# Query rows transposed on TensorE, and half of the gate/up weight rounded beside the first five row pairs

**Trace summary.** One profiled execution on the slowest core, in us unless ns is written; L12 is line 12 of the kernel. 1 busy time (PEld: TensorE's weight loads), 2 busy tenths in 40 slices (PEclk: granted clock), 3 DMA queues, 4 the chain that ended last, 5 costly groups with the idle time before them and its releaser, 6 DMA issues.

```text
span 2073.6 us, 26338 instructions; the slowest of 8 cores (2023.5 to 2073.6 us)
## 1 busy us (share of the span) xinstructions
PE 1670.6 (81%) x7296; PEld 724.5 (35%) x7296; DVE 1173.3 (57%) x1441; ACT 742.0 (36%) x1196; POOL 906.4 (44%) x692
## 2 busy tenths in 40 slices
PE   2346454355867899999999999999977999999998
PEld 0112121122323344444444444444433444444443
DVE  2256567346776366666778777776643333434333
ACT  4345344333451266664445544555410000000000
POOL 2346458344433046675777888876642000000000
PEclk9668777677888999999999999999988999999999
DMA  9989898554756435643444443431497575675671
GB/s 233 221 237 253 181 237 242 170 193 123 245 182 213 133 111 139 147 114 73 110 110 110 110 110 110 110 89 52 111 266 181 132 142 140 155 147 145 146 157 65
DMA packets 317710, 318.61 MB, mean 154 GB/s; under 512 B 211832, under 2 KB 259328, under 8 KB 310528
## 3 DMA queue, kind: packets, MB, share of 16 engines
q1 hardware_dynamic: 292224, 237.23, 44.2%
q10 hardware_dynamic: 25344, 79.70, 14.9%
HBM read 187.90 MB, written 78.65 MB: 129 GB/s over the span
## 4 chain that ended last, share of the span: by engine, by line
PE 40%; DMA 20%; DVE 10%; issue 10%; SPq 9%; POOL 6%; ACT 4%; DVEq 0%; ACTq 0%; POOLq 0%
PE P L1270 22%; PE P L1332 12%; SPq L529 5%; DMA hqT<-hq_d 4%; DMA xnTr<-xnT_d 3%; PE P L1233 3%; DMA xi_d<-xi 2%; PE P L1340 2%; DMA wt_d<-small 2%; DMA wcst<-wk 2%; DMA hq_d<-hq 1%; DMA wq<-wq 1%; POOL hq L1187 1%; POOL xn L1125 1%; SPq L298 1%
## 5 line engine op out<-in xcount | busy, mean ns | idle before, releaser
L1270 PE MATMUL P<-Wall,Sg 128*128 128x512 fp8e4 x2048 | 464.5, 379 | 4.3 <-DVE G L971 3.6
L1270 PE MATMUL P<-Wall,xiT 128*128 128x512 fp8e4 x1536 | 359.2, 382 | 34.7 <-ACT U L689 30.6
L1173 POOL TENSOR_TENSOR hbuf<-hbuf,G 128x512 f32<-128x512 f32 x192 | 249.9, 1305 | 263.9 <-ACT G L693 261.5
L1270 PEld LDWEIGHTS P<-Wall,Sg 128*128 128x128 f16 x2048 | 199.1, 98 | 250.3 <-issue 15.1
L689 ACT COPY U<-P 128x512 f32<-128x512 f32 x384 | 217.1, 586 | 192.1 <-PE P L1270 148.9
L1332 PE MATMUL P<-WD,Sd 128*128 128x512 fp8e4 x1024 | 236.9, 385 | 11.8 <-ACT V L771 7.9
L1270 PEld LDWEIGHTS P<-Wall,xiT 128*128 128x128 f16 x1536 | 149.6, 98 | 223.4 <-issue 49.0
L1233 PE MATMUL P<-Wq,xnTr 128*128 128x512 bf16 x512 | 149.3, 457 | 88.1 <-DMA xnTr<-xn 88.1
L771 ACT COPY V<-P 128x512 f32<-128x512 f32 x48 | 28.1, 586 | 507.8 <-PE P L1332 500.1
L693 ACT ACTIVATE G<-G,late 128x512 f32<-128x512 f32 x192 | 139.2, 725 | 190.9 <-DVE G L971 190.7
L1332 PE MATMUL P<-WD,hqT 128*128 128x512 fp8e4 x768 | 178.0, 390 | 21.4 <-DMA hqT<-hq_d 20.6
(11 more groups left out here) (92 smaller groups left out, 1925.5 us busy)
## 6 DMA issues: line engine op xcount, KB each, us to landing
hq_d<-hq SPq DMA_DIRECT2D x128, 256.0 KB, 2.7
xbuf<-x SPq DMA_DIRECT2D x32, 512.0 KB, 11.3
sst<-wg ACTq DMA_DIRECT2D x32, 512.0 KB, 8.5
sst<-wu ACTq DMA_DIRECT2D x32, 512.0 KB, 9.1
qst<-wg SPq DMA_DIRECT2D x16, 1024.0 KB, 10.2
qst<-wu SPq DMA_DIRECT2D x16, 1024.0 KB, 7.0
dsum<-wd ACTq DMA_DIRECT2D x32, 512.0 KB, 5.4
dst<-wd SPq DMA_DIRECT2D x16, 1024.0 KB, 7.9
```

The costliest lines, as they stand in the source:

```text
L1173: m.up(g.tensor_tensor(h, h, gt, ALU.mult))
L1270: last = te.matmul(ps, lhs[kb], wslot(w, c, kb, s), start=(fresh and kb == 0), stop=(kb == 3), skip_group_check=True)
```

**Starting point.**

| what | before |
|---|---|
| time, median of 3 | 2058.89 us (2057.24 to 2147.41) |
| profiled execution, its own time | 2075.14 us |
| its span, slowest core | 2073.6 us |
| spans of the 8 cores | 2023.5 to 2073.6 us |
| PE / PEld busy | 1670.6 / 724.5 us |
| DVE / ACT / POOL busy | 1173.3 / 742.0 / 906.4 us |
| DMA moved | 318.61 MB, mean 154 GB/s |

**Computes.**

```
xn = layernorm(x)
query, key_, value = xn @ Wq, xn @ Wk, xn @ Wv
gq = sum(query * softmax(query / 32), axis=1)
p  = gq[:, None, :] * key_
gk = sum(p * softmax(p / 32), axis=1)
attn = query + (gk[:, None, :] * value) @ Wr
act_quant(x)    = round(127 x / max|x| by row), clipped
weight_quant(w) = clip(round(w / mean|w|), -1, 1) * mean|w|
h = silu(act_quant(xn) @ wq(w_gate).T) * (act_quant(xn) @ wq(w_up).T)     # 4096 wide
y = x + attn + act_quant(h) @ wq(w_down).T
```

**Modification.** Three things. In the query pass TensorE turns the tiles with an identity matrix into the halves of P2, and ScalarE copies them out; the query products have P0 and P1 left. ScalarE issues the loads of the transposed rows for the key passes, and fewer weight sums stand in a round. Gate/up visits the first five pairs twice, at first with chunks 0 and 1 and then with 2 and 3, so the 16 quads of chunks 2 and 3 are rounded beside the first ten units; the h of these units is spilled to memory and read back. J takes the bf16 query weight that is in SBUF, and not a second read of it.

```diff
+NA = 5
+VISITS = [(p, (0, 1)) for p in range(NA)] + [(p, (2, 3)) for p in range(NA)] + [(p, (0, 1, 2, 3)) for p in range(NA, NP)]
+UNITS = [(p, c, v) for v, (p, cs) in enumerate(VISITS) for c in cs]
+ROUND_UNIT = [NS + 2 * (k // 4 + 1) + (k % 4) // 2 for k in range(4 * (NA - 1))]
+ROUND_UNIT += [k + 4 for k in range(4 * (NA - 1), 4 * NP)]
-QUADS = [(w, c, kb) for w in range(2) for c in range(4) for kb in range(4)]
-QUAD_STEP = ([11, 12, 13, 14, 15, 15] + [16, 16, 17, 17, 18, 18, 19, 20, 21, 21]
-             + [22, 23, 24, 25, 25, 26, 27, 28, 29, 29, 30, 31] + [32, 33, 34, 35])
+QUADS = [(w, c, kb) for w in range(2) for c in range(2) for kb in range(4)]
+QUADS += [(w, c, kb) for c in (2, 3) for w in range(2) for kb in range(4)]
+QUAD_STEP = [16, 17, 18, 19, 20, 21, 22, 23, 27, 28, 28, 29, 29, 30, 31, 31]
+QUAD_UNIT = {16: 0, 17: 0, 18: 1, 19: 1, 20: 2, 21: 2, 22: 3, 23: 4, 24: 4, 25: 5, 26: 6, 27: 6, 28: 7, 29: 8, 30: 8,
+             31: 9}
-GSUM = {r: 3 for r in range(-1, 9)}
-USUM = {r: 3 for r in range(10, 20)}
+GSUM = {r: 2 for r in range(-1, 15)}
+USUM = {r: 3 for r in range(15, 26)}
...
+    PT = [P[2][:, i * 512:(i + 1) * 512].bitcast(BF16) for i in range(2)]
+    def pq(i):
+        return P[i % 2 if i < NT else i % 3]
...
 # sync_prog
-            def turn_x(t):
-                xn_turned[t % 2].up(sp.dma_start_transpose(
-                    out=xnTr[t % 8].rearrange("p (k n) -> p k n", k=8), in_=xn16[t % 2]), 16)
-            def load_wq(j):
-                wq_loaded[j % 2].up(sp.dma_start(out=wq32[j % 2], in_=wq_h[(j % 8) * 128:(j % 8 + 1) * 128, :]), 16)
+            def spill(u):
+                for m in (m11, m22, m12, m21):
+                    sp.wait_ge(m.h, u + 1)
+                h_spilled[u % 2].up(sp.dma_start(out=h_d[u], in_=hbuf[H_SLOT[u]]), 16)
+            def load_back(k):
+                p, c = k // 2, k % 2
+                sp.wait_ge(h_spilled[c].h, 16 * (p + 1))
+                h_free(sp, H_OF[("old", p, c)])
+                h_back[c].up(sp.dma_start(out=hbuf[H_SLOT[H_OF[("old", p, c)]]], in_=h_d[2 * p + c]), 16)
...
 # scalar_prog
+            def load_xk(t):
+                a.wait_ge(qk_done.h, NT - 7 + t if t < 4 else NT + t - 3)
+                a.wait_ge(xnT_stored[t % 2].h, 16 * ((24 + t) // 2 + 1 if t < 4 else 16))
+                xk_loaded[t % 4].up(a.dma_start(out=xnTr[t % 4], in_=xnT_d[t]), 16)
             def expo(i):
...
+                if NT - 4 <= i < 2 * NT - 4:
+                    load_xk(i - NT + 4)
+            def keep_xnT(t):
+                a.wait_ge(xn_turned.h, t + 1)
...
+                xnT_done.up(a.copy(xnTr[t % 8], PT[t % 2]))
...
 # vector_prog
-                j_added.up(v.tensor_tensor(J16[j % 2], P[(64 + j) % 3], wq32[j % 2], ALU.add))
+                j_added.up(v.scalar_tensor_tensor(J16[j % 2], Wq16[j % 8], 32.0, P[(64 + j) % 3], ALU.mult, ALU.add))
...
             combine(0)
             for u in range(NU):
-                p, c = u // 4, u % 4
+                p, c, vi = UNITS[u]
...
+                for n in range(16, 32):
+                    if QUAD_UNIT[n] == u - 1:
+                        quad_t(n)
...
-                if c == 2 and p + 1 < NP:
-                    combine(p + 1)
+                if u == V_LAST[vi] - 1 and vi + 1 < len(VISITS):
+                    combine(vi + 1)
...
 # gpsimd_prog, gate/up
                 gated(u, m11, si11, ad11, G11, 0, 0)
+                for n in range(16, 32):
+                    if QUAD_UNIT[n] == u:
+                        quad(n)
...
+                todo = [k for k in range(4 * NP) if ROUND_UNIT[k] == u]
+                for k in todo[:1]:
+                    round_h(k)
                 gated(u, m22, si22, ad22, G22, 1, 1)
+                for k in todo[1:]:
+                    round_h(k)
...
 # tensor_prog
+            def turn(t):
+                te.wait_ge(xn16_done.h, t + 1)
+                if t >= 2:
+                    te.wait_ge(xnT_done.h, t - 1)
+                for k in range(8):
+                    last = te.transpose(PT[t % 2][:, k * 128:(k + 1) * 128], xn16[t % 2][:, k * 128:(k + 1) * 128],
+                                        ident[:])
+                xn_turned.up(last)
+            turn(0)
+            turn(1)
+            for i in range(64):
+                t = i % NT
+                if i + 2 < NT:
+                    turn(i + 2)
+                if 2 <= i < NT + 2:
+                    sums(i - 2)
...
+                at(te, w2_done, prev + 1)
```

More of the change, by code:

```diff
@@ new lines @@
+V_FIRST = [min(u for u in range(NU) if UNITS[u][2] == v) for v in range(len(VISITS))]
+V_LAST = [max(u for u in range(NU) if UNITS[u][2] == v) for v in range(len(VISITS))]
+FIRST_USE = [min(u for u in range(NU) if UNITS[u][1] == c) for c in range(4)]
+NS = 2 * NA
+H_USES = [("new", u) for u in range(NS)]
+for _p in range(NA):
+    H_USES += [("new", NS + 2 * _p), ("new", NS + 2 * _p + 1), ("old", _p, 0), ("old", _p, 1)]
+H_USES += [("new", u) for u in range(2 * NS, NU)]
+H_SLOT = [j % 4 for j in range(NS)] + [j % 5 for j in range(NS, len(H_USES))]
@@ new lines @@
+H_OF = {use: j for j, use in enumerate(H_USES)}
+ROUNDS = []
+for _p in range(NA):
+    ROUNDS += [(_p, 2, H_OF[("new", NS + 2 * _p)]), (_p, 3, H_OF[("new", NS + 2 * _p + 1)]),
+               (_p, 0, H_OF[("old", _p, 0)]), (_p, 1, H_OF[("old", _p, 1)])]
+for _p in range(NA, NP):
+    ROUNDS += [(_p, c, H_OF[("new", 4 * _p + c)]) for c in range(4)]
+ROUND_UNIT = [NS + 2 * (k // 4 + 1) + (k % 4) // 2 for k in range(4 * (NA - 1))]
+ROUND_UNIT += [k + 4 for k in range(4 * (NA - 1), 4 * NP)]
+ROUND_OF = {h: k for k, (_, _, h) in enumerate(ROUNDS)}
@@ L236, in build_nc @@
         vr_cast = sig("vr_cast")
-        qd_loaded = sigs("qd_loaded", 3)
+        qd_loaded = sigs("qd_loaded", 9)
         qp1 = sig("quad_scaled")
@@ L382, in sync_prog @@
                     load_wc(9 + 2 * r)
-                if r == 9:
+                if r == 15:
                     spread_total(0)
-                for n in range(32):
+                    load_quad(0)
+                    load_quad(1)
+            nvr = 0
+            for r in range(16, 32):
+                if r == 25:
+                    turn_gk(0)
+                if r == 26:
+                    spread_total(1)
+                for n in range(2, 16):
                     if QUAD_STEP[n] == r + 1:
                         load_quad(n)
[L388 to L405, removed]
-            def load_wq(j):
[L409 to L412, removed]
-                wq_loaded[j % 2].up(sp.dma_start(out=wq32[j % 2], in_=wq_h[(j % 8) * 128:(j % 8 + 1) * 128, :]), 16)
+                for _ in range(2 if r == 16 else VR.get(r, 0)):
+                    if nvr < 16:
+                        load_vr(nvr)
+                        nvr += 1
+            load_quad(16)
+            load_quad(17)
             def store_j(j):
@@ L456, in load_wd @@
                 wd_loaded[i].up(sp.dma_start(out=WD[q][:], in_=wd_d[q]), 16)
+            nback = 0
             for u in range(NU):
-                p, c = u // 4, u % 4
[L460 to L463, removed]
+                p, c, vi = UNITS[u]
+                if u == V_FIRST[vi] and vi + 1 < len(VISITS):
+                    load_xiT(sp, vi + 1)
+                if 1 <= u <= NS:
+                    spill(u - 1)
+                for n in range(20, 32):
+                    if max(0, QUAD_UNIT[n] - 1) == u:
+                        load_quad(n)
+                if c == 1 and 7 <= p:
+                    n = 2 * (p - 7)
                     if n:
@@ L480, in sync_prog @@
                     load_wd(2, 5)
[L481 to L484, removed]
+                for k in range(4 * NP):
+                    if ROUND_UNIT[k] == u:
+                        store_hq(2 * k)
+                        store_hq(2 * k + 1)
+                if u == 28:
                     spread_total(2)
@@ L529, in load_hT, with h_free, load_xiT @@
                 hT_loaded[p % 2].up(sp.dma_start_transpose(out=out, in_=hq_d[rows(t), :]), 16)
-        def load_xiT(sp, p):
-            if p == 0:
+        def h_free(eng, h):
+            prev = max([g for g in range(h) if H_SLOT[g] == H_SLOT[h]], default=-1)
+            if prev < 0 and H_SLOT[h] < 4:
+                return
+            if prev < 0:
+                eng.wait_ge(qp3.h, 32)
+                eng.wait_ge(qt1.h, 32)
+                return
+            if prev in ROUND_OF:
+                eng.wait_ge(hq_done.h, 2 * ROUND_OF[prev] + 2)
+            else:
+                eng.wait_ge(h_spilled[prev % 2].h, 16 * (prev // 2 + 1))
+                eng.wait_ge(h_max.h, prev + 1)
+        def load_xiT(sp, vi):
+            p = VISITS[vi][0]
+            if vi == 0:
                 sp.wait_ge(j_done.h, 8)
-            if p >= 2:
-                sp.wait_ge(p3.h, 8 * (p - 1))
-            if p == 0:
                 for i in range(2):
                     sp.wait_ge(xi_stored[i].h, 16 * NTB)
+            if vi >= 2:
```

(161 more changed lines are left out.)

328 lines of the change are left out of this document (133 added, 195 removed).

**Predicted.** Prediction: TensorE not the limit up to 628 us, DMA at 0.94 in the query pass; VectorE paces the first ten gate/up units. 2059 - 48 - 80 - 10 + 25 + 12 + 3 = 1961 us, range 1915 to 2012.

**After the run.** The edit cost 5.6% of the run time.

| what | before | after |
|---|---|---|
| median | 2065.8 us (4 runs) | 2179.57 us (2168.73 to 2188.94) |
| ratio, 95% interval | 1 | 1.0564 [1.0482, 1.0645] |
| profiled execution, its span | 2075.14, 2073.6 us | 2188.94, 2187.4 us |

The change makes the kernel 5.6% slower, where 1961 us had been forecast. The medians are over all runs of a kernel; the ratios leave out runs in which the cores of one die ran longer at a lower granted clock.

What follows compares the result with a forecast made beforehand.

Steps and rivals of the forecast that it cites:

- Query pass: Query pass: 32 transposing transfers leave the DMA queues, chain of 15 to 16 us through two PSUM buffers; 345 to about 297, minus 48.
- not the limit: Up to 628 us: TensorE does not bound the kernel, busy 163 of 345 us in query pass, 153 of 283 in key passes.
- Key passes: Key passes: transposed-row loads move from SyncE to ScalarE, three tiles ahead, ending 87 us of waits; six quads fewer; minus 80.
- J: Stage J, between key passes and gate/up: it loses its weight loads, minus 10 us.
- Units 0 to 9 of gate/up: First ten gate/up units: sixteen quads and doubled combining make VectorE the pace at 14.5 us a unit, plus 25 us.
- Units 12 to 19: Gate/up units 12 to 19: GpSimd does three gatings and two roundings of h, 13.0 us; plus 12 us.
- From unit 20 on: Late in the kernel: the later, tighter end of the down weight costs plus 3 us.
- The way to the slower side that was named: Query pass gain lost to longer two-buffer chain, key passes 25 us less, first twenty units 16 us; near 2075 us, no separate chance.

**Why the prediction was wrong.**

The kernel was forecast at 1961 us, 98 less than before, and took 2179.57 us, 5.6% more [1.0482, 1.0645]. The main cause is the program order in the query pass. The change puts the eight transposes of the tile two ahead in front of a query product on TensorE, and the copy of a turned row in front of the exponential on ScalarE. That row comes late from GpSimd, so both engines wait for it with work behind it that is ready, and a round of two tiles takes 23.9 us. With both orders turned round and the same work, transfers and two PSUM buffers, the last query matmul starts at 292 us and not at 398, and the kernel takes 2078.23 us. So 101 us come from there, where the whole loss is 114 us (2179.57 against 2065.8). The kernel is then level with the kernel before (1.0047 [1.0009, 1.0086]) and not faster, for gate/up eats what the passes give: its first unit comes 105 us sooner than in the kernel before, and from there to the mark of unit 63 it takes 107 us longer. In the changed kernel that stretch is 94 us longer.

Step by step:

- Query pass, 345 to 297 us by transfers taken out and a chain of 15 to 16 us a round. This is the step that failed. It moved to 398 us. The forecast added up the chain of maximum, exponential and weighting, and gave the transposes and their copies no term at all, as TensorE was "not the limit"; it did not ask what would stand behind them in the order of TensorE and ScalarE while GpSimd's row is not there. In the waits of the changed kernel they hold TensorE 170 us between 80 and 540 us. The Trainium skill says in "TensorE: Matmul & The Clock Gate", under "LDWEIGHTS — get the stationary operand into the array", that weight loads may be pulled ahead but matmuls stay in program order. The trace agrees: the product of 16 matmuls at 209.31 us starts only after the transposes at 207.65, with its PSUM free since 197.8. The size of the term was sound for the work alone, since with both orders turned round most rounds take 15.6 to 17.5 us and the pass 292 us, beside the 297 forecast.
- Key passes, 80 us less, as the row loads leave SyncE's queue. The mechanism was right: the wait of 87 us for these loads is gone. The size was off by half, 41 us. The change also moved a weight mean that comes back from memory into this stretch: VectorE waits 40.7 us in it for two of them, where before only one, 9.6 us, stood there. The first wait, 23.4 us, holds all behind it in VectorE's order, and TensorE stands still for 24.7 us with it. The forecast had no term for this; taking the wait away was not tried.
- J, 10 us less without its weight loads: 16 us, and the 27 us of VectorE's waits for them are gone.
- Units 0 to 9 of gate/up, 25 us more for VectorE's quad steps. Right in direction, 54 us in size (121 to 175). VectorE is busy 15.2 us a unit, close to the 14.5 of the forecast, but the unit takes 17.5: busy time was taken for the length of a unit. The three VectorE steps of a quad were put at 3.43 us and took 4.48 (1440 + 1644 + 1399 ns), as more of them now run beside GpSimd's. With VectorE's steps cut to 32 columns the units take 135 us and the kernel 2140.37; with GpSimd's cap cut to 64 columns 152 us and 2162.64. So VectorE's steps are the larger part, and the two engines' parts aren't separate, since the cap makes VectorE's steps slower. With the quad steps of VectorE and ScalarE moved to the end of the unit, VectorE's last two steps took 25 us less, and yet the ten units took 168 us: the steps stood ahead of a sum that ScalarE waits for, and TensorE waits for the copies behind it in ScalarE's order.
- Units 12 to 19, 12 us more for GpSimd: 14 us over units 10 to 19. The size came out by luck: its working had GpSimd busy 13.0 us a unit, which against units of 12.1 us gives 7 us over eight units and not 12, and seven of these eight units took 13.8 us or more.
- From unit 20 on, 3 us. The forecast passed over that the steps of the down weight had also been moved within a unit. Units 20 to 63 took 26 us more. With these steps back at their old places they took 561 us on the slowest core and the kernel 2159.06 us; over the eight cores the medians are 558 us before, 591 after the change and 566 with the steps put back, so 25 of 32 us are the placement.
- The last stage, behind the mark of unit 63, was 24 us longer. In the experiments, none of which touched it, it is 548 to 568 us, around the 552 of the kernel before. Over the eight cores the medians are 547 us before and 559 after, and within the changed kernel's one execution it runs from 543 to 576. So part of the 24 us is the scatter of the slowest core, and what part is the change's stays open.

The way to the slower side that was named (the chain through two buffers eats the pass's gain) pointed at the right stage and the wrong mechanism, and its 2075 us were 105 short of the time.

**What to carry to other kernels.**

When work moves from a queue of its own onto an engine, look up what produces its operand and how late, and then what stands behind it in that engine's order; a cheap operation whose input is late costs its whole wait to everything behind. Put such work behind the operations whose operands are ready, on the engine that does it and on the one that takes its output away. Busy time that is moved beside a stage in which another engine is full can cost more than its sum: here 25 us were forecast from VectorE's busy time and the ten units grew by 54 us.

**What the runs showed of the hardware.**

A VectorE subtraction of two fp8 operands of 128x512 took 0.69 us with GpSimd idle and 2.19 us beside a GpSimd cap of 128x2048 f32. The Trainium skill, "GPSIMD Engine Reference", "Specifications", has GpSimd share its SBUF interfaces with VectorE, with contention for instructions with two SBUF inputs. The trace agrees: the subtraction has two such inputs and took 1.50 us longer. The cap itself took 2.67 us there, and 1.89 us where no fp8 step of VectorE ran with it; it had started while VectorE's first step of the quad, also with two SBUF inputs, was still running.

What it costs did not depend on the size of the VectorE step. Cut to 128x32, the last step of a quad took 0.19 us with GpSimd idle and 1.70 us beside the cap, 1.51 us longer. The full step ended 0.54 us after the cap and the cut one 0.05 us after it (733.92 and 733.87 us), in both cases its own length less about 0.15 us. So in these two places VectorE's step got little or nothing done until GpSimd's had ended. Over the first ten units the two fp8 steps had means of 1644 and 1399 ns in the changed kernel and 747 ns each when they were moved to where GpSimd is mostly idle.

Eight transposes of 128x128 took 1.01 us after a wait of 13 us, at a granted clock of 0.50 (1.2 GHz), and 0.61 us behind a full product in the same trace, at 1.00 (2.4 GHz).
